# Attention of a transformer block: position tables and context of two heads at a time

## The chip, the cores and the metric

The kernel runs on one core of one Trainium2 chip. What counts is its device time in microseconds (us); a lower time is better. The core has five engines that run side by side and wait for each other by semaphores: TensorE (PE in the rows; its weight loads are PEld), VectorE (DVE), ScalarE (ACT), GpSimd (POOL) and SyncE (SP), which here only issues DMA transfers. 16 DMA engines move the data.

## The reference

The block takes x (16 batches, 512 positions, 256 features, fp32), normalises it, adds attention with relative positions, normalises again and adds a mixture of experts. The change concerns the attention alone, of which this is the core (16 heads of 16 features; t = 512, span 128):

```python
rel = jnp.arange(t)[None, :] - jnp.arange(t)[:, None]
rel_pos = jnp.clip(rel + ATT_SPAN, 0, 2 * ATT_SPAN - 1)
p2c_pos = jnp.clip(-rel + ATT_SPAN, 0, 2 * ATT_SPAN - 1)
scores = jnp.einsum('bhqd,bhkd->bhqk', Q, K) * scale
pos_key = (rel_emb @ Wpk.T + bpk).reshape(2 * ATT_SPAN, N_HEADS, D_K)
c2p = jnp.einsum('bhqd,shd->bhqs', Q, pos_key) * scale
c2p = jnp.take_along_axis(c2p, rel_pos[None, None, :, :], axis=-1)
pos_query = (rel_emb @ Wpq.T + bpq).reshape(2 * ATT_SPAN, N_HEADS, D_K)
p2c = jnp.einsum('bhkd,shd->bhks', K, pos_query) * scale
p2c = jnp.take_along_axis(p2c, p2c_pos[None, None, :, :], axis=-1)
scores = scores + c2p + jnp.swapaxes(p2c, -1, -2)
probs = jax.nn.softmax(scores, axis=-1)
ctx = jnp.einsum('bhqk,bhkd->bhqd', probs, V)
```

So every score needs two entries of position tables (256 positions wide): one table row belongs to the query (C), one to the key (P), and which entry is taken depends on the distance between the two.

## The kernel before

It runs in stages, one after the other: setup (modulation, and the tables' right-hand sides, called tabs), Q, K and V, attention (`build_attention`), then what follows. All arithmetic is fp32, some of it with split operands in the format fp32r.

Attention has one loop over the 16 batches (`turns`), with the 16 heads of a batch written out inside. A head has four tiles of 128 queries by 512 keys. For every head:

- generate (L889): TensorE makes the two tables, C into the bank b_C and P into b_P, for the four blocks of 128 positions, in two halves of two blocks. A product contracts the 64 rows of the head (a pair of heads shares the 128 rows of a slot `st`) and is 256 columns wide. VectorE copies b_C into genC (L843), ScalarE b_P into genP (L803).
- fix (L778): GpSimd adds a triangle of corrections to three of the four blocks of each table, with two operations for each table.
- write (L694): SP issues two transfers that store the tables in a scratch tensor of DRAM, in rows of 256 values with a pitch of 384.
- shear (L704): SP issues six transfers that read them back with a pitch one smaller, by which each row arrives shifted by its own distance. The two middle blocks of a table come in two transfers over 64 partitions each (320 positions to a row, 160 KB), the first and the last block together in one transfer over 128 partitions (256 positions to a row, 256 KB). The results are CS and PS.
- For each tile: score (L901) multiplies Q and K into a bank b_S and adds the transposed blocks of PS to it on TensorE; bias (L850) adds CS on VectorE and takes the row's maximum; exp (L810) runs on ScalarE; turn (L922) transposes the probabilities on TensorE into b_T; copy (L817) brings them to probsT on ScalarE; and the context product (L961) multiplies them with the values, accumulating into b_X over the four tiles of a head.

The context has two products at each tile, of 32 or 17 output rows, which go to two column groups of TensorE's array. The even head uses the output rows 0 to 63, the odd one 64 to 127. When both heads of a pair are done, VectorE copies b_X (L885).

The order is written out by hand. In step k, TensorE does the score of tile k + 6 (LEAD), the turn of tile k + 4 (TLEAD), sometimes half of a generate, and the context of tile k. VectorE and ScalarE follow the same steps. SP runs once for each head (L738 to L753): it waits until the tiles of head n are scored, loads head n + 6, issues the shears of head n + 3 and then the writes of head n + 4. A shear waits until the write of its own table has landed (L709) and until VectorE has used up the buffer it overwrites (L707). Tables and sheared tables have four buffers each (NB). At the start of the stage, four heads are generated and written and three are sheared before the loop. SP's one queue carries the head loads, shears, writes, the stores of the context (`store`) and the loads of the values (`load_vals`), in this order of issue.

## Time and profile before

| | |
|---|---|
| median of 3 runs | 4820.41 us (4815.45 to 4823.54) |
| the profiled execution's own time | 4819.55 us |
| its span, first to last instruction | 4817.7 us |
| TensorE, busy share of the span | 81% (3916.1 us) |
| VectorE / ScalarE / GpSimd | 56% / 51% / 49% |
| mean granted clock of TensorE | 0.873 of 2.4 GHz |
| moved by DMA | 1249.86 MB, mean 259 GB/s |

The span is the time between the first and the last instruction of the profiled execution; the execution's own time is a little more. A busy share is an average over stages with different limits, so that a stage has to be read by itself. The granted clock is 1.00 where TensorE runs at 2.4 GHz and 0.50 where it runs at 1.2 GHz.

### The profile page before, as it was taken

To read this page: it belongs to the slowest core of one execution; us is meant where nothing else is said; L and a number is where in the kernel's file an instruction comes from. 1 tells how busy PE (TensorE), PEld (TensorE's weight loads), DVE (VectorE), ACT (ScalarE), POOL (GpSimd) and SP (SyncE) were. 2 spreads that over 40 slices of the span, in tenths; PEclk is the share of its full clock that TensorE was granted. 3 is DMA by queue.
4 is the path that set the end of the run, shared out by engine and by line. 5 is a ranking of instruction groups with operands and counts; after the bars stand their busy time and mean duration, and the time that the engine had idled before them with its cause. 6 is when DMAs were issued, how large, how long until landed. Compare 5 with 4: busy or idle time off the path is not lost. (4 is left out here: it accounts for less than half of the span.)

```text
span 4817.7 us, 88331 instructions
## 1 busy us (share of the span) xinstructions
PE 3916.1 (81%) x23269; PEld 2799.7 (58%) x23269; DVE 2697.3 (56%) x6275; ACT 2458.4 (51%) x4398; POOL 2355.4 (49%) x2297
## 2 busy tenths in 40 slices
PE   6684999999999999999999956566536999999800
PEld 4563666556666566666556646555535877888600
DVE  3662444444444444444444446565535878888777
ACT  0342666656666666566666622211115877777600
POOL 0003434334434334343334307777774777777766
PEclk7895999989999999999999966666658999999955
DMA  4697999999999999999999954444477888888799
GB/s 128 210 316 226 269 280 278 275 273 273 281 280 277 280 273 280 279 278 281 275 274 282 276 166 157 160 169 169 161 275 258 281 272 275 280 279 281 257 388 407
DMA packets 826497, 1249.86 MB, mean 259 GB/s; under 512 B 77491, under 2 KB 661588, under 8 KB 817109
## 3 DMA queue, kind: packets, MB, share of 16 engines
q1 hardware_dynamic: 770980, 1081.34, 72.9%
q0 software_dynamic: 55296, 167.85, 8.7%
q10 hardware_dynamic: 176, 0.20, 0.0%
q8 instruction: 15, 0.25, 0.0%
q14 instruction: 30, 0.24, 0.0%
HBM read 680.95 MB, written 568.14 MB: 259 GB/s over the span
## 5 line engine op out<-in xcount | busy, mean ns | idle before, releaser
L858 DVE CUSTOM_DVE_ANT_0 at_scores<-at_bS,at_CS 128x512 f32<-128x512 f32 x1030 | 712.6, 692 | 1224.7 <-PE at_bS L917 1222.2
L814 ACT ACTIVATE at_probs<-at_scores,at_negmax 128x512 f32<-128x512 f32 x1030 | 744.2, 722 | 881.9 <-DVE at_negmax L858 877.7
L787 POOL TENSOR_TENSOR at_tri_val<-at_tri,at_genC 128x384 f32<-128x384 f32 x260 | 216.5, 833 | 1399.3 <-DVE at_genC L847 1399.1
L1764 POOL DMA_INDIRECT yk<-sx_y,sx_ids x640 | 669.4, 1046 | 298.7 <-issue 216.0
L961 PE MATMUL at_bX<-at_probsT,at_val 128*32 128x256 f32 (+1 forms) x4096 | 652.3, 397 | 4.6 <-ACT at_probsT L822 3.4
L926 PE MATMUL at_bT<-at_ident,at_probs 128*128 128x128 f32 x4112 | 636.1, 279 | 0.0
L1231 POOL DMA_INDIRECT rows<-po_hrow,po_idx x512 | 534.8, 1045 | 154.4 <-issue 150.1
L822 ACT ACTIVATE at_probsT<-at_bT 128x512 f32<-128x512 f32 x1028 | 598.7, 582 | 0.0
L917 PE MATMUL at_bS<-at_ident,at_PS 128*128 128x128 f32 x2575 | 522.0, 302 | 0.0
L926 PEld LDWEIGHTS at_bT<-at_ident,at_probs 128*128 128x128 f32 x4112 | 498.1, 144 | 0.4 <-issue 0.4
L913 PE MATMUL at_bS<-at_st 48*128 48x512 f32 (+3 forms) x1030 | 364.6, 354 | 45.2 <-DMA at_PS<-scrP 44.4
L847 DVE COPY at_genC<-at_bC 128x512 f32<-128x512 f32 x522 | 360.5, 691 | 38.9 <-POOL at_cx L775 18.2
L917 PEld LDWEIGHTS at_bS<-at_ident,at_PS 128*128 128x128 f32 x2575 | 270.2, 144 | 186.7 <-issue 120.8
L911 PEld LDWEIGHTS at_bS<-at_st 64*128 64x128 f32 x772 | 145.5, 188 | 337.0 <-issue 215.9
L807 ACT ACTIVATE at_genP<-at_bP 128x512 f32<-128x512 f32 x522 | 301.7, 578 | 53.5 <-PE at_bP L897 53.5
L897 PE MATMUL at_bC<-at_tab,at_st 64*128 64x256 f32 x1044 | 267.9, 337 | 44.7 <-DMA at_st<-stack 40.2
L911 PE MATMUL at_bS<-at_st 64*128 64x128 f32 (+2 forms) x772 | 303.4, 393 | 0.0
L1931 PE MATMUL sx_px<-sx_ident,sx_xr 128*128 128x128 f32 x1296 | 184.2, 282 | 143.7 <-DMA sx_xr<-rows 118.4
L913 PEld LDWEIGHTS at_bS<-at_st 48*128 48x128 f32 x1030 | 198.1, 192 | 157.9 <-issue 141.8
L792 POOL TENSOR_TENSOR at_genP<-at_genP,at_tri_val 128x384 f32<-128x384 f32 x260 | 260.0, 1000 | 20.4
L792 POOL TENSOR_TENSOR at_genC<-at_genC,at_tri_val 128x384 f32<-128x384 f32 x260 | 259.6, 998 | 20.4
L1845 DVE TENSOR_TENSOR sx_xlo<-sx_px,sx_xhi 128x512 fp32r<-128x512 f32 x324 | 208.0, 683 | 101.6 <-ACT sx_xhi L1791 94.5
(280 smaller groups left out, 7358.4 us busy)
## 6 DMA issues: line engine op xcount, KB each, us to landing
scrC<-at_genC SPq DMA_DIRECT2D x260, 512.0 KB, 4.9
scrP<-at_genP SPq DMA_DIRECT2D x260, 512.0 KB, 5.7
sx_xr<-rows SPq DMA_DIRECT2D x164, 640.0 KB, 5.1
at_CS<-scrC SPq DMA_DIRECT2D x518, 160.0 KB, 3.1
at_PS<-scrP SPq DMA_DIRECT2D x518, 160.0 KB, 3.8
fi_yk<-yk SPq DMA_DIRECT2D x18, 4096.0 KB, 19.7
at_CS<-scrC SPq DMA_DIRECT2D x259, 256.0 KB, 3.5
at_PS<-scrP SPq DMA_DIRECT2D x259, 256.0 KB, 4.4
```

The lines of the kernel that those rows point to most:

```text
L792: nc.gpsimd.tensor_tensor(gen[:, r, cols], gen[:, r, cols], tri_val[:, k, :, :], ALU.add).then_inc(fixed, 1)
L814: nc.scalar.activation(probs[t % 2][:, :], scores[t % 2][:, :], ACT.Exp, bias=negmax[:, qb:qb + 1], scale=-1.0).then_inc(exped, 1)
L822: nc.scalar.activation(probsT[n % 2][:, :, qb * P:(qb + 1) * P], b_T[tr % 2][:, :] .rearrange("p (k q) -> p k q", q=P), ACT.Copy).then_inc ...
L847: nc.vector.tensor_copy(genC[n % NB][:, 2 * half:2 * half + 2, :], b_C[:, :].rearrange("p (a s) -> p a s", a=2)).then_inc(c_out, 1)
L858: nc.vector.tensor_tensor_reduce(out=scores[t % 2][:, :], in0=b_S[t % 2][:, :], in1=CS[n % NB][:, qb, :], scale=-SCALE, scalar=BIG, op0=AL ...
L911: nc.tensor.matmul(b_S[t % 2][:, 0:qb * P], st[u][left, 0, q], st[u][left, 1, 0:qb * P], start=True, stop=True, skip_group_check=True)
L913: nc.tensor.matmul(b_S[t % 2][:, qb * P:T], st[u][right, 0, q], st[u][right, 1, qb * P:T], start=qb == 0, stop=True, skip_group_check=True)
L917: mm = nc.tensor.matmul(b_S[t % 2][:, kb * P:(kb + 1) * P], PS[n % NB][:, kb, q], ident[:, :], start=False, stop=True, is_transpose=True, ...
L926: mm = nc.tensor.transpose(b_T[tr % 2][:, kb * P:(kb + 1) * P], probs[tr % 2][:, kb * P:(kb + 1) * P], ident[:, :])
L961: mm = nc.tensor.matmul(b_X[pair % 2][r:r + rows, 0:2 * P], val[u][:, g, kb, DKS * h:DKS * h + rows], probsT[h][:, kb, w * 2 * P:(w + 1) * ...
L1231: nc.gpsimd.indirect_dma_start(d["rows"], bass.IndirectOffsetOnAxis(ap=idx[u][:, t, k:k + 1], axis=0), hrow[u][:, t, :], None).then_inc(sc ...
L1764: nc.gpsimd.indirect_dma_start(d["yk"], bass.IndirectOffsetOnAxis(ap=ids[j][:, t:t + 1], axis=0), y[j][:, t, :], None).then_inc(added[j % ...
```

## The change

The unit of the tables and of the context becomes a pair of heads instead of one head.

- The right-hand side of a generate holds both heads of a pair, with their values interleaved (position s of head h in column 2 s + h) and zeros where a head's row meets the other head's column. A product contracts 128 rows and is 512 columns wide, one for each block and table.
- The tables, the scratch tensors, CS, PS and the triangle are all interleaved in this way and twice as wide, with two buffers instead of four. What reads the sheared table of one head (`of_head`) reads every second element.
- A pair's C and P are written by two transfers (rows of 512 values). They are read back by twelve. The middle blocks of a table come in two transfers over 64 partitions as before, with rows twice as wide. The first block comes in two transfers over 64 partitions each, of 192 positions for the first half of the rows and 256 for the second, and the last block in two, of 256 and 192 positions.
- SP runs once for each pair: it waits until the tiles before pair p are scored, loads two heads, shears pair p + 1 and writes pair p + 2. Three pairs are generated ahead of the loop (AHEAD), two are written and one is sheared. Step k does the score of tile k + 10, the turn of tile k + 8 and, in the second four tiles of a pair, one block of a generate.
- The context runs at every second step, for both heads of the pair: four products, in four column groups. probsT has four buffers instead of two.
- Setup clears its table buffers on GpSimd and writes each table by two operations over 64 partitions with a step of two in place of one. The tabs are twice as large.

```diff
@@ setup, VectorE
-                    ins = nc.vector.scalar_tensor_tensor(
-                        out=tab[:, g % 2, i, :], in0=src, scalar=rmask[:, 2 * i + 1:2 * i + 2],
-                        in1=part[:, i, :].bitcast(F32), op0=ALU.mult, op1=ALU.add)
-                    link(ins)
+                    for h, r in enumerate((slice(0, P // 2), slice(P // 2, P))):
+                        ins = nc.vector.scalar_tensor_tensor(
+                            out=tab[r, g % 2, i, :].rearrange("p (s h) -> p s h", h=2)[:, :, h], in0=src[r, :],
+                            scalar=rmask[r, 2 * i + 1:2 * i + 2], in1=part[r, i, :].bitcast(F32),
+                            op0=ALU.mult, op1=ALU.add)
+                        link(ins)
@@ attention, sizes
-        NB = 4
+        NB = 2
         LOAD = 6
-        AHEAD = 4
-        SHEAR = 3
-        LEAD, TLEAD = TT + 2, TT
+        AHEAD = 3
+        WRITE = 2
+        PAIR = 2 * TT
+        LEAD, TLEAD = PAIR + 2, PAIR
...
-        PIECES = 3
+        PIECES = 6
...
+        def of_head(row, h):
+
+            return row.rearrange("p (k h) -> p k h", h=2)[:, :, h]
+
+        def next_block(t):
+
+            return (t // PAIR + AHEAD, t % PAIR - TT) if t % PAIR >= TT else None
...
-                    sp.dma_start(d[t][i, P:P + size].rearrange("(t p n) -> p t n", p=P, n=PITCH)[:, :, 0:S],
-                                 src[i][:, :, :]).then_inc(written[k][i], 16)
+                    sp.dma_start(d[t][i, 2 * P:2 * P + size].rearrange("(t p n) -> p t n", p=P, n=2 * PITCH)
+                                 [:, :, 0:2 * S], src[i][:, :, :]).then_inc(written[k][i], 16)
...
+                        sp.dma_start(bass.AP(b.tensor, b.offset + 2 * (T + r),
+                                             [list(b.ap[0]), [2 * (T + P), 2], [1, 2 * HALF]]),
+                                     bass.AP(a.tensor, a.offset + 2 * (P * PITCH + r * PITCH),
+                                             [[2 * (PITCH - 1), 64], [2 * P * PITCH, 2], [1, 2 * HALF]]))\
                             .then_inc(sheared[k][i], 16)
...
-                    b = dst[i][:, :, :]
-                    sp.dma_start(bass.AP(b.tensor, b.offset, [list(b.ap[0]), [3 * T + 2 * P, 2], [1, EDGE]]),
-                                 bass.AP(a.tensor, a.offset + P,
-                                         [[PITCH - 1, P], [3 * P * PITCH - P, 2], [1, EDGE]]))\
-                        .then_inc(sheared[k][i], 16)
+                    for blk, r, c0, n in ((0, 0, 0, EDGE - 64), (0, 64, 0, EDGE), (TT - 1, 0, 0, EDGE),
+                                          (TT - 1, 64, 64, EDGE - 64)):
+                        first = blk * P - P if blk else 0
+                        skip = 0 if blk else P
+                        b = dst[i][r:r + 64, :, :]
+                        sp.dma_start(bass.AP(b.tensor, b.offset + 2 * (blk * T + first + c0),
+                                             [list(b.ap[0]), [1, 2 * n]]),
+                                     bass.AP(a.tensor, a.offset + 2 * (blk * P * PITCH + r * (PITCH - 1) + skip + c0),
+                                             [[2 * (PITCH - 1), 64], [1, 2 * n]])).then_inc(sheared[k][i], 16)
@@ attention, SP's loop
-                for n in range(H):
-
-                    sp.wait_ge(scored, at(it * TILES + TT * (n + 1)))
-                    load_head(it, n + LOAD)
-                    shear(it, n + SHEAR)
-                    write(it, n + AHEAD)
+                for p in range(PAIRS):
+
+                    sp.wait_ge(scored, at(it * TILES + PAIR * p))
+                    for n in range(2 * p + LOAD, 2 * p + LOAD + 2):
+                        load_head(it, n)
+                    shear(it, p + 1)
+                    write(it, p + WRITE)
@@ attention, GpSimd
+                    both = [P, TT - 1, P, 2]
+                    nc.gpsimd.tensor_tensor(tri_val[:, k, :, :].rearrange("p t (s h) -> p t s h", h=2),
+                                            tri[:, k, :].rearrange("p (s h) -> p s h", h=2)
+                                            .unsqueeze(1).to_broadcast(both),
+                                            gen[:, r, 2 * c0:2 * c0 + 2].unsqueeze(2).to_broadcast(both),
                                             ALU.mult).then_inc(tri_made, 1)
@@ attention, VectorE and TensorE
-                    out=scores[t % 2][:, :], in0=b_S[t % 2][:, :], in1=CS[n % NB][:, qb, :],
+                    out=scores[t % 2][:, :], in0=b_S[t % 2][:, :], in1=of_head(CS[n // 2 % NB][:, qb, :], n % 2),
...
-                    for a in range(2):
-                        blk = 2 * half + a
-                        mm = nc.tensor.matmul(bank[:, a * S:(a + 1) * S], st[u][rows, k, blk * P:(blk + 1) * P],
-                                              tab[rows, n // 2 % PAIRS, k, :], start=True, stop=True)
-                    mm.then_inc(made, 1)
+                    nc.tensor.matmul(bank[:, :], st[p % (SLOTS // 2)][:, k, blk * P:(blk + 1) * P],
+                                     tab[:, p % PAIRS, k, :], start=True, stop=True).then_inc(made, 1)
...
-                    mm = nc.tensor.matmul(b_S[t % 2][:, kb * P:(kb + 1) * P], PS[n % NB][:, kb, q],
+                    mm = nc.tensor.matmul(b_S[t % 2][:, kb * P:(kb + 1) * P], of_head(PS[n // 2 % NB][:, kb, :], n % 2)[:, q],
                                           ident[:, :], start=False, stop=True, is_transpose=True,
                                           skip_group_check=True)
...
+                    if k % 2 == 0:
+                        pair, kb = k // PAIR, k % PAIR // 2
...
+                        for h in range(2):
+                            rows = DKS if h else 32
+                            for w in range(2):
+                                r = 64 * h + 32 * w
+                                mm = nc.tensor.matmul(b_X[pair % 2][r:r + rows, 0:2 * P],
+                                                      val[u][:, g, kb, DKS * h:DKS * h + rows],
+                                                      probsT[2 * (pair % 2) + h][:, kb, w * 2 * P:(w + 1) * 2 * P],
+                                                      start=kb == 0, stop=kb == TT - 1)
+                        mm.then_inc(summed, 1)
```

## Rows read from the trace of the kernel before

**Rows 1.** Windows: busy PE, PEld, DVE, ACT, POOL; clock, DMA, GB/s. Stage; calm stretch
```profile
441.24:2804.94 2363.70, 2327.25 (x14641) 1437.41 (x14641) 1115.84 (x2702) 1492.39 (x2572) 927.28 (x1024) 0.96 0.94 276
...
2500.00:2700.00 200.00, 197.47 (x1284) 122.15 (x1283) 98.06 (x237) 130.82 (x227) 80.36 (x89) 1.00 0.94 280
```

**Rows 2.** Windows of TensorE alone, 50 us at full clock
```profile
1550.00:1600.00 50.00, 49.93 (x329) 1.00 0.92 274
```

**Rows 3.** Waits of engines, 500 to 2700 (total us, times, longest)
```profile
PE at_bS L913 <- DMA at_PS<-scrP: 26.9, 33, 2.4
```

**Rows 4.** Waits of SP's queue, 500 to 2700
```profile
SPq L709 <- DMA scrC<-at_genC: 333.8, 144, 3.5
SPq L715 <- DMA scrC<-at_genC: 228.4, 73, 5.2
...
SPq L684 <- PE at_bS L917: 18.7, 24, 4.1
```

**Rows 5.** Timeline, weight loads of one head (start us, us, then idle before)
```profile
1504.01 0.18 PEld L913 LDWEIGHTS at_bS<-at_st 48*128 48x128 f32 x1 [0.42 <-issue]
...
1504.60 0.47 PEld L926 LDWEIGHTS at_bT<-at_ident,at_probs 128*128 128x128 f32 x4
...
1505.24 0.29 PEld L897 LDWEIGHTS at_bC<-at_tab,at_st 64*128 64x128 f32 x2 [0.17 <-issue]
...
1505.90 0.12 PEld L961 LDWEIGHTS at_bX<-at_probsT,at_val 128*17 128x17 f32 x4
...
1506.44 0.18 PEld L911 LDWEIGHTS at_bS<-at_st 64*128 64x128 f32 x1 [0.42 <-issue]
...
1512.77 0.18 PEld L913 LDWEIGHTS at_bS<-at_st 48*128 48x128 f32 x1 [0.41 <-issue]
```

**Rows 6.** Timeline, TensorE: products in one column group in setup, the context's in two
```profile
17.58 3.57 PE L319 MATMUL su_pa<-su_wmod,su_silu 128*16 128x512 f32 x4 [17.58 <-DVE su_silu L228]
...
1505.90 0.61 PE L961 MATMUL at_bX<-at_probsT,at_val 128*17 128x256 f32 x4
```

**Rows 7.** Groups by form, 500 to 2700 (busy us, mean ns of one)
```profile
L858 DVE CUSTOM_DVE_ANT_0 at_scores<-at_bS,at_CS 128x512 f32<-128x512 f32 x964 | 666.9, 692 | 1122.2 <-PE at_bS L917 1121.5 <-ACT at_probs L814 0.7
...
L961 PE MATMUL at_bX<-at_probsT,at_val 128*17 128x256 f32 x1924 | 302.8, 394 | 0.0
...
L917 PEld LDWEIGHTS at_bS<-at_ident,at_PS 128*128 128x128 f32 x2410 | 251.3, 143 | 173.3 <-issue 110.8
...
L792 POOL TENSOR_TENSOR at_genC<-at_genC,at_tri_val 128x384 f32<-128x384 f32 x241 | 240.7, 999 | 18.9
L787 POOL TENSOR_TENSOR at_tri_val<-at_tri,at_genP 128x384 f32<-128x384 f32 x241 | 200.7, 833 | 0.0
```

**Rows 8.** Timeline of SP's queue, one head
```profile
1500.56 1.23 SPq L715 DMA_DIRECT2D at_CS<-scrC  x2
...
1504.50 0.37 SPq L701 DMA_DIRECT2D scrC<-at_genC  x1
...
1509.91 1.23 SPq L715 DMA_DIRECT2D at_CS<-scrC  x2
```

**Rows 9.** Windows of TensorE: shears, their end, writes (last two columns: DMA share, GB/s)
```profile
1502.00:1505.00 3.00, 3.00 (x22) 1.00 0.89 258
...
1514.00:1516.00 2.00, 2.00 (x14) 1.00 0.87 182
1516.00:1518.00 2.00, 2.00 (x17) 1.00 1.09 382
```

**Rows 10.** A wait of TensorE in the timeline, and the window behind it
```profile
1022.78 0.49 PE L913 MATMUL at_bS<-at_st 48*128 48x512 f32 x1 [1.81 <-DMA at_PS<-scrP]
...
1023.20:1050.50 27.30, 27.30 (x103) 0.50 0.90 274
```

**Rows 11.** Setup's table op by form; DMA issue of the table's load (KB, us to landing)
```profile
L302 DVE SCALAR_TENSOR_TENSOR su_tab<-su_full,su_rmask,su_part 128x256 f32<-128x256 f32 x8 | 3.9, 484 | 0.3
...
at_tab<-tabs SPq DMA_DIRECT2D x1, 2048.0 KB, 10.4
```

More of the change, by code:

```diff
@@ L194, in _ @@
             nc.gpsimd.memset(one[:, :], 1.0).then_inc(zeroed, 1)
+            nc.gpsimd.memset(tab[:, :, :, :], 0.0).then_inc(tab_cleared, 1)
         @block.scalar
@@ L753, in _ @@
                         load_vals((it + 1) % TURNS, 0)
+            sp.wait_ge(scored, at(TURNS * TILES))
+            for n in range(LOAD, SLOTS):
+                load_head(TURNS, n)
+            shear(TURNS, 1)
             sp.wait_ge(paired, at(TURNS * PAIRS))
@@ L834, in _ @@
             with turns(act) as it:
-                for k, t, tr, g, half in steps():
+                for k, t, tr, new in steps():
                     exp(it, t)
-                    if half is not None:
-                        p_copy(it, g, half)
+                    if new:
+                        p_copy(it, *new)
                     copy(it, tr)
@@ L865, in _ @@
             dve.wait_ge(zeroed, 1)
-            for n in range(AHEAD):
-                for half in range(2):
-                    c_copy(0, n, half)
+            for p in range(AHEAD):
+                for blk in range(TT):
+                    c_copy(0, p, blk)
             for t in range(LEAD):
                 bias(0, t)
-                if t in before:
-                    c_copy(*before[t])
+                if next_block(t):
+                    c_copy(0, *next_block(t))
             with turns(dve) as it:
-                for k, t, tr, g, half in steps():
+                for k, t, tr, new in steps():
                     bias(it, t)
-                    if half is not None:
-                        c_copy(it, g, half)
+                    if new:
+                        c_copy(it, *new)
                     if k % (2 * TT) == 2 * TT - 1:
@@ L931, in _ @@
             pe.wait_ge(x_cleared, 2)
-            for n in range(AHEAD):
-                for half in range(2):
-                    generate(0, n, half)
+            for p in range(AHEAD):
+                for blk in range(TT):
+                    generate(0, p, blk)
             for t in range(LEAD):
                 score(0, t)
-                if t in before:
-                    generate(*before[t])
+                if next_block(t):
+                    generate(0, *next_block(t))
                 if t >= 2:
```

194 lines of the change are left out of this document (88 added, 106 removed).

## The prediction

> **What bounds the kernel now.** I read the windows of the attention stage first, then the waits of the engines and of SP's queue, then one head of the timeline, then the data rates. The stage takes 2363.7 us of the span of 4817.7, and nothing outside it changes but the setup of the tables and the loads ahead of it. Two resources are full at once: TensorE is busy 2327 us (98%), the 16 DMA engines 94% at 276 GB/s [rows 1]. The reader is to see that neither leads. TensorE waits for a sheared table 26.9 us in 2200 [rows 3]; SP's queue waits for its scratch writes 334 + 228 us, and only 18.7 us for the scores that pace it [rows 4]. So SP's chain (issue shears, issue writes, wait until they land) and TensorE's chain have nearly one length, and a gain on one alone is soon given back at the other. In calm stretches TensorE needs 8.76 us a head [rows 5]: 329 records in 50 us [rows 2], at 57 to a head (14,641 in the stage's 257.5 heads [rows 1]), gives 8.66. A pair is 17.4 us (17.3 to 17.5). The whole stage is 1030 tiles or 128.75 pairs in 2363.7: 18.36 a pair. The missing us is mostly the clock: a DMA wait of 1.81 us is followed by 27 us at 1.2 GHz, where 103 records pass in 27.3 us [rows 10], or 3.78 us a tile against 2.17, 1.74 times as long.
>
> **TensorE.** A pair has 8 tiles. In one tile [rows 5] the score takes 0.59, the turn 0.64, a generate 0.66, the context 0.54 (differences of starts, with each one's drain).
> Context: two column groups today, four records in 0.61 us [rows 6], each 0.39 long [rows 7]. In setup four records of one column group alone take 3.57 us, one after the other [rows 6]; here two records with two behind them fit in 0.61, so groups run beside each other and only the two passes of a product follow one another. Afterwards it is issued at every second tile with four groups. Bounds: all four abreast, 0.54 plus some 0.04 for four more weight loads (four take 0.12 [rows 5]), 0.58 for two tiles, saving 8 x 0.54 - 4 x 0.58 = 2.0 us a pair; or two at a time, with another pair of passes of 0.2 each (0.61 less one 0.39), 0.98, saving 0.4. I take 2.0, because nothing in the records tells group two from group three.
> Generate: before 16 products of 64x256 a pair, after 8 of 128x512, the same 4096 columns. Eight weight loads go, and the change from 128 rows to 64 ahead of each of the four generates, which shows as a gap of 0.17 us on the weight load [rows 5]. Between 0 and 0.24 x 4; I take 0.15 x 4 = 0.6.
> Score: same products. Its transposed tables are read with a step of two elements as weights. A load takes 143 ns [rows 7]; the step costs from nothing to a doubling, 20 x 0.14 = 2.8 us a pair. I take nothing, for no row shows a slower fp32 load, and keep 2.8 for the range.
> So TensorE's pair falls from 17.4 to 14.8 us (14.4 to 19.2).
>
> **The covers.** VectorE, ScalarE and GpSimd are busy 98, 131 and 80 of 200 us [rows 1], per 18.3 us 9.0, 12.0 and 7.3, with the same elements afterwards. ScalarE's is under 14.8; its copies of the P table now fall into four steps in a row, where 0.72 + 0.58 + 0.58 stand against TensorE's 0.59 + 0.64 + 0.5 + half of 0.58, 2.0: it fits narrowly. The bias op of 692 ns [rows 7] reads its table with a step of two: from nothing to doubled, 5.5 us a pair, which would make VectorE 14.5, still just covered; I take nothing. GpSimd's two ops on three 128-column blocks take 0.83 + 1.0 us a table, 7.3 us a pair [rows 7]; the new ones end in a run of two, from nothing to doubled. GpSimd idles over half its time [rows 1], so at 7.3 it hides; doubled, 14.6 stands level with TensorE and the P write goes out late.
>
> **DMA and SP.** Bytes of a pair: written 2.10 MB as before in half as many packets of 2 KB; read back 2.23 MB instead of 2.36 (the two corner quarters of 64 positions go); heads 0.43, values and context 0.14. Rates now [rows 9]: writes 382 GB/s, shears 258, and at their end 182. A head's shears fill what its period of 8.75 leaves beside 1.26 MB of writes and head at 380 (3.3 us): 5.4 us for 1.18 MB. In this is a lull: SP issues no shear until the write has landed, 1504.50 to 1509.91 [rows 8], and by then only the end of the second write and a head stand in the queue. Afterwards there is one such wait in a pair, not two, and behind it 1.05 MB of the P write and two heads. Bounds for the shears of a pair: 2.23 MB at 218 GB/s (1.18 MB in 5.4 us) 10.2 us; at 300, more than the best of these rows because the packets double, 7.4. I take 8.9. With 2.53 MB at 380 (6.6 us) and 0.14 MB (0.4 us) the DMA's pair is 15.9 us (14.4 to 17.2).
> SP issues 12 shears of some 0.61 us [rows 8], two heads of up to 1.2 and two writes of 0.37, 10.4 us, under the period. But SP starts a pair only when the pair before is scored: load heads, shear, then write. The P table lands some 2.3 + 7.3 + 2.5 = 12 us after that with an empty queue, and by then TensorE is 2.8 us short of needing it. Today it looks three heads ahead, then only one pair. Writes of the pair before that still stand in the queue eat this reserve.
>
> **The sum.** DMA 15.9 now leads TensorE 14.8, so TensorE waits up to 1.1 us a pair. A wait of 1.81 us was followed by half clock [rows 10] and one of 1.1 may be at times; for that I add 0.3: 16.2 us a pair, my estimate. The longer lead gives 1034 tiles, 129.25 pairs: 2094 us. Some 47 us at the start stay at half clock, 19 us as today. 2113 against 2364: -251.
> Added once: setup writes each table half as two ops of 0.48 us plus a link of 0.04 instead of one [rows 11], 16 more on a chain that ScalarE's next step waits for, +8. The table's load doubles from 2 MB landing in 10.4 us [rows 11]; VectorE waits for cleared buffers 2.5 us longer than that now, so of some 5 us more I count 4. The first pair has four serial blocks to copy instead of two (+3.3) and 12 shears ahead of the first score instead of 6 (+3.7). At the end two head writes no longer stand behind the last shear, -2. Together +17. Clearing the new setup table on GpSimd is hidden under the input loads, else 2 us.
> 4817.7 - 251 + 17 = 4584 of span; the profiled run took 1.9 us more (4819.55, median of the runs 4820.41): 4586.
>
> **The rivals.**
> A, TensorE leads after all: shears at 300 GB/s give a DMA pair of 14.4. Then 14.8 + 0.3 = 15.1, 1952 + 19 against 2364, -393, +17 and the 1.9: 4444. For it speaks the halved packet count and the lost lull; against it that no shear stretch of these rows runs over 258.
> B, the half rows. The edge blocks are today one transfer over 128 partitions, 256 KB; they become four over 64 of 96 and 128 KB, each issued for 0.6 us, so that a table's four need 2.4 us of SP for 0.46 MB. If every piece moves at 218 GB/s, shears take 10.2 and the pair 17.2; TensorE waits 2.4 us of it, as long as the longest wait of today [rows 3], and the clock falls often: 0.4 more, 17.6. 2275 + 19, -70, +17: 4767. The shears' tail of 182 GB/s speaks for it, the 258 against.
> The Trainium skill, SBUF — State Buffer, section "Door 1: The DMA port swizzle", says that a transfer over partitions 0 to 63 reaches 8 of 16 ports, at most some 218 GB/s; by that alone the shears of a pair would take 10.2 us, this rival. The trace half agrees: 258 in a stretch that mixes half and whole transfers.
> C, the four groups go two at a time: TensorE's pair 14.8 + 1.6 = 16.4, plus 0.3: 2158 + 19, +17: 4651. Only a count of starts in the records can tell.
> The Trainium skill, TensorE: Matmul & The Clock Gate, "Measured speedup vs the span model", has 2.38 times for three column tiles; four groups by that share (0.79 each) would take 4 x 0.54 / 3.17, about 0.7 us instead of 0.58, an estimate, 0.4 us a pair more, and the DMA would cover it. The trace shows two groups side by side and no row has three or four.
> D, slower, through the clock. With only one pair of reserve, a wait of 1.8 us sends TensorE to 1.2 GHz for 27 us, and each such stretch costs 27 x (1 - 1/1.74) = 11.5 us [rows 10]. At B's 17.2 it may recur each third pair: 14.8 + 3.8 + the waits between of 0.8 = 19.4 a pair, 2507 + 19 against 2364, +162, +17: 4999. It turns slower than before where a pair passes 18.0, one long stretch in 3.6 pairs ((18.0 - 14.8) into 11.5). The stepped reads at their upper bounds end there too (14.8 + 2.8 and more). Against it: after a half-clock stretch the queue has run empty, and several pairs follow without a wait; today 33 waits leave the stage's mean clock at 0.96 [rows 1, 3].
>
> **How the numbers follow.** Forecast (15.5 to 16.8 a pair, 4495 to 4665) 0.48; A 0.14; B 0.14; C 0.14; D 0.10. The range takes A's time and B's, not D's: 4440 to 4770; the likeliest's own is 4495 to 4665. Below it I leave 0.08, above 0.11. About 0.2%, 10 us, is what a measurement of this kernel can tell from none. Slower holds D less the part in which it stays just faster, 0.08; same 0.03; faster 0.89.
>
> **What would show it.** Context records: eight a step, four starting together, half the steps. Generate 128x512, pair of loads behind the turn without a gap. Weight loads of the table still 143 ns, bias 692, GpSimd 1.67 and 2.0 a table. A pair at 16.2 from the stage's windows, TensorE busy near 91%, DMA share 95% or more, TensorE's wait on the P table grown from 27 us to over 100; if that wait stays small, A holds; if the granted clock is under 0.85, D. I am wrong if the stage does not fall under 2300 us, or if ScalarE or VectorE becomes what TensorE waits for.

## The result, and the profile after

The changed kernel takes 4586.34 us (median of 4 runs, 4580.19 to 4595.08) against 4817.93 for the one before, a ratio of 0.9521 (95% interval 0.9499 to 0.9543). The forecast was 4586. The sum met the time, in part by luck: several of its terms were off and cancelled, and they are taken apart below.

The attention stage of the changed kernel, in the same view as [rows 1]: stretch, its length, busy time of PE, PEld, DVE, ACT and POOL with their counts, granted clock, DMA share, GB/s.
```profile
450.93:2566.10 2115.17, 2007.06 (x13641) 1312.07 (x13641) 1093.32 (x2708) 1500.68 (x2578) 839.01 (x512) 0.98 1.03 301
```
2115.2 us over 129.25 pairs are 16.36 us a pair; before it was 18.34 (2361.3 from the first score to the last context, over its 128.75). Outside the stage the first score comes 9.7 us later (450.93 against 441.24), and what follows the stage took 7 us more. The same kernel profiled once more had 4560.2 us of span: its first score came at 440.0, its stage took 2106.6 and the rest 2013.6, where the first profile has 450.9, 2115.2 and 2022.4. So each of the three parts scatters by 9 to 11 us from one profile to the next, and only the timed rounds carry the ratios.

What TensorE waited for, 600 to 2500 (total us, times, longest), as in [rows 3]:
```profile
PE at_bX L980 <- ACT at_probsT L847: 52.5, 116, 0.5
PE at_bC L919 <- DMA at_st<-stack: 33.5, 22, 2.6
PE at_bS L934 <- DMA at_PS<-scrP: 9.7, 29, 0.7
```
The wait for the P table, on which the forecast's argument hung, is smaller than before. In its place stand two others: once a pair the context waits for ScalarE's copy, and every fifth pair the generate waits for a head. SP's queue, same stretch, as in [rows 4] (those are of 500 to 2700):
```profile
SPq L699 <- PE at_bS L938: 478.8, 117, 9.8
SPq L730 <- DMA scrC<-at_genC: 109.3, 58, 2.9
SPq L724 <- DMA scrC<-at_genC: 61.6, 32, 3.1
```
Before, the queue waited 562 us for its scratch writes and 19 for scores in 2200. Now it waits 4.1 us a pair for scores (478.8 / 117) and 1.5 for the landing of writes. The 4.1 us are no slack of SP's chain: they pass while the C write is under way, and in 90 of 116 pairs (58 + 32) the shears must wait for its landing after that. One pair in the timeline of SP's queue, as in [rows 8]:
```profile
1560.28 1.26 SPq L730 DMA_DIRECT2D at_CS<-scrC  x2
...
1568.19 0.42 SPq L716 DMA_DIRECT2D scrC<-at_genC  x1
...
1575.97 1.26 SPq L730 DMA_DIRECT2D at_CS<-scrC  x2
```
From the first shear to the C write are 7.9 us of issues, from there to the next first shear 7.8. Over all pairs of 600 to 2500 the trace has 8.35 us from the C write to its landing, 0.1 from there to the first shear, and 7.9 to the next write: 16.4, the mean pair. So SP's chain (write, landing, shears, write) is closed in the changed kernel too. And the mean hides two kinds of pair. Every fourth one, whose C write is the first behind a store and a load of values (0.8 MB), takes 18.3 us from C write to C write, with 10.2 us to the landing; the other three take 15.7 with 7.7. Nearly all waits for heads fall 14 to 15 us behind such a store.

The calm pair in the timeline of TensorE, as in [rows 5, 6]:
```profile
1559.96 0.49 PE L934 MATMUL at_bS<-at_st 48*128 48x512 f32 x1
...
1561.26 0.63 PE L980 MATMUL at_bX<-at_probsT,at_val 128*32 128x256 f32 x8
1561.82 0.32 PE L932 MATMUL at_bS<-at_st 64*128 64x128 f32 x1
...
1565.22 0.63 PE L980 MATMUL at_bX<-at_probsT,at_val 128*32 128x256 f32 x8 [0.42 <-ACT at_probsT L847]
...
1575.56 0.49 PE L934 MATMUL at_bS<-at_st 48*128 48x512 f32 x1
```
Eight context records take 0.63 us where four took 0.61, and the next score starts 0.56 after them: all four column groups run abreast. From score to score the pair is 15.60 us (1559.96 to 1575.56), not 14.8. The groups by form, 500 to 2500, as in [rows 7], show one reason:
```profile
L882 DVE CUSTOM_DVE_ANT_0 at_scores<-at_bS,at_CS 128x512 f32<-128x512 f32 x978 | 688.1, 704 | 915.2 <-PE at_bS L938 908.5 <-ACT at_probs L839 6.7
...
L938 PEld LDWEIGHTS at_bS<-at_ident,at_PS 128*128 128x128 f32 x2447 | 369.0, 207 | 173.5 <-issue 108.4
...
L818 POOL TENSOR_TENSOR at_genC<-at_genC,at_tri_val 128x768 f32<-128x768 f32 x123 | 224.7, 1827 | 9.6
```
A weight load of every second fp32 element is 207 ns, not 143. The stepped read of VectorE's bias costs 12 ns (704 against 692), and GpSimd's op over twice the columns 1.83 us where two of 1.00 would be 2.0.

The DMA issues of 600 to 2500 (count, KB each, median us to landing):
```profile
DMA packets 299274, 575.02 MB, mean 303 GB/s; under 512 B 29931, under 2 KB 59627, under 8 KB 299274
...
scrC<-at_genC SPq DMA_DIRECT2D x116, 1024.0 KB, 7.9
```
116 pairs in 1900 us are 16.4 a pair; 575.02 MB over 116 are 4.96 MB. The mean rate rose from 277 GB/s in the same stretch of the kernel before to 303.

### The profile page after: what moved, and what is told of

It is laid out like the page before. It is cut to its first block and busy times, and to the rows that moved or that the text cites. A ratio compares the mean times of both kernels' runs of the same rounds, so it can differ in the third digit from the quotient of the medians.

```text
span 4588.5 us, 84666 instructions
## 1 busy us (share of the span) xinstructions
PE 3600.3 (78%) x22270; PEld 2673.5 (58%) x22270; DVE 2685.5 (59%) x6305; ACT 2472.4 (54%) x4412; POOL 2274.3 (50%) x1778
## 5 line engine op out<-in xcount | busy, mean ns | idle before, releaser
L882 DVE CUSTOM_DVE_ANT_0 at_scores<-at_bS,at_CS 128x512 f32<-128x512 f32 x1034 | 727.3, 703 | 986.9 <-PE at_bS L938 976.8
L812 POOL TENSOR_TENSOR at_tri_val<-at_tri,at_genC 128x768 f32<-128x768 f32 x131 | 193.3, 1476 | 1264.0 <-DVE at_genC L872 1263.9
L938 PE MATMUL at_bS<-at_ident,at_PS 128*128 128x128 f32 x2585 | 592.5, 328 | 0.0
L938 PEld LDWEIGHTS at_bS<-at_ident,at_PS 128*128 128x128 f32 x2585 | 390.2, 207 | 184.3 <-issue 116.1
L980 PE MATMUL at_bX<-at_probsT,at_val 128*32 128x256 f32 (+1 forms) x4096 | 325.0, 392 | 57.9 <-ACT at_probsT L847 57.9
L919 PE MATMUL at_bC<-at_tab,at_st 128*128 128x512 f32 x528 | 264.0, 500 | 85.8 <-DMA at_st<-stack 81.4
L1949 PEld LDWEIGHTS sx_px<-sx_ident,sx_xr 128*128 128x128 f32 x1296 | 143.6, 143 | 182.7 <-issue 113.2
L1850 ACT ACTIVATE sx_y<-sx_py,sx_weight 128x256 f32<-128x256 f32 x640 | 248.3, 470 | 0.0
```

Source lines behind the costliest of these rows:

```text
L882: nc.vector.tensor_tensor_reduce(out=scores[t % 2][:, :], in0=b_S[t % 2][:, :], in1=of_head(CS[n // 2 % NB][:, qb, :], n % 2), scale=-SCAL ...
L938: mm = nc.tensor.matmul(b_S[t % 2][:, kb * P:(kb + 1) * P], of_head(PS[n // 2 % NB][:, kb, :], n % 2)[:, q], ident[:, :], start=False, sto ...
L980: mm = nc.tensor.matmul(b_X[pair % 2][r:r + rows, 0:2 * P], val[u][:, g, kb, DKS * h:DKS * h + rows], probsT[2 * (pair % 2) + h][:, kb, w ...
L1949: mm = nc.tensor.transpose(p_x[c][:, t * P:(t + 1) * P], xr[j][:, t, c * P:(c + 1) * P], ident[:, :])
```

## The experiments

Every ratio is to the kernel before, in runs on the same chip, with its 95% interval. After the result I held this theory: TensorE leads the changed kernel (15.6 us a pair, SP waits for it), and what the mean pair has on top is lost to late heads. Its rival was the forecast's: the DMA engines lead. Stage times are from the first score to the last context of each profile. The runs come from three chips, and one of them (experiments 3, 5, the four full edges and the quarter rows) takes 4784.7 us for the kernel before where the others take 4815.8 and 4822.4; so a stage time of it lies some us below what another chip would show.

**1. One thing less for TensorE.** The weights of the table's product are read from neighbouring elements:
```diff
-of_head(PS[n // 2 % NB][:, kb, :], n % 2)[:, q],
+PS[n // 2 % NB][:, kb, n % 2 * T:n % 2 * T + T][:, q],
```


> The changed kernel, but the matmul that adds the position table to the scores reads its weights from neighbouring elements instead of every second one; same buffers, waits and transfers. The scores then hold other table values. Theory 1 (TensorE leads; a load of stepped fp32 weights costs 207 ns instead of 143 and a score part of that): the load is back at 143 ns, 0.54 us a pair, 129 pairs, -70: 4500 to 4535 us. Theory 2 (the DMA engines lead): loads of 143 ns, but the time stays at 4575 to 4600.


Measured 4582.8 us, 0.950 (0.947 to 0.953). The edit did what it says; the group by form of 600 to 2500:
```profile
L938 PEld LDWEIGHTS at_bS<-at_ident,at_PS 128*128 128x128 f32 x2328 | 242.6, 143 | 166.3 <-issue 104.9
```
But the time stayed, and the waits of TensorE in the same stretch tell why:
```profile
PE at_bX L980 <- ACT at_probsT L847: 63.0, 117, 0.7
PE at_bC L919 <- DMA at_st<-stack: 58.0, 31, 2.5
PE at_bS L934 <- DMA at_PS<-scrP: 22.5, 50, 0.8
```
The three waits grew from 95.7 to 143.5 us, 0.41 us a pair, and took most of the 0.54; the stage's mean clock went from 0.98 to 0.97, which may be the rest. Theory 1 falls: what TensorE saves, the waits give back.

**2. The context alone back to two groups.**
```diff
-                    if k % 2 == 0:
+                    if True:
...
-                        for h in range(2):
+                        for h in (k % 2,):
```


> The changed kernel, but the context takes one head in each step again, two column groups at a time, twice as many starts; everything else is as changed. Theory 1 (TensorE leads, and four groups run abreast): the 2.0 to 2.1 us a pair come back, 129 pairs, +260, less what the waits for heads give back, 4780 to 4850 us. Theory 2 (the DMA engines lead at 15.9 us or more and TensorE has slack): only part shows, 4586 to 4680.


Measured 4705.2 us, 0.9764 (0.9734 to 0.9795), between the two theories. The stage:
```profile
445.20:2680.70 2235.50, 2234.71 (x13648) 1345.77 (x13650) 1087.91 (x2710) 1496.97 (x2580) 838.99 (x512) 1.00 0.99 285
```
Here TensorE does lead: busy 2234.7 of 2235.5, clock 1.00, not one wait of it in the list. Its pair is 17.30. Since the changed kernel's mean is 16.36, of TensorE's saving only 0.94 us a pair, 121 us, reaches the time.

**3. Fewer bytes.** Of the P table two of four blocks are written:
```diff
-                                 [:, :, 0:2 * S], src[i][:, :, :])
+                                 [:, 0:TT - 2 * k, 0:2 * S], src[i][:, 0:TT - 2 * k, :])
```


> The changed kernel, but of the P table only the first two of four blocks are written to scratch; all of it is still read back, so the scores hold old values in two blocks. 0.52 MB less a pair, 4.43 instead of 4.96 MB, at 303 GB/s 14.6 us instead of 16.4. Theory 1 (the DMA engines lead by bytes): the lead passes to TensorE, 15.6 us a pair against 16.4 to 16.6, clock near 1, no waits for heads: 4460 to 4495 us. Theory 2 (latency of the chain write, shear, score leads, not the rate): the write lands only 1.3 us sooner, and the wait for heads stays: 4560 to 4590.


Measured 4488.1 us on a chip that runs the kernel before in 4784.7; the ratio 0.9373 (0.9342 to 0.9403) is the number to use: 71 us less than the changed kernel. As ratios, theory 1 had 0.926 to 0.933 and theory 2 0.946 to 0.953; theory 1 is the nearer, and its signs came (clock near 1, no waits for heads). The stage in the windows:
```profile
444.42:2461.40 2016.98, 1958.45 (x13637) 1287.31 (x13641) 1088.71 (x2708) 1496.55 (x2578) 838.27 (x512) 1.00 1.01 282
```
And all that TensorE waited for in it, from 600 on:
```profile
PE at_bX L980 <- ACT at_probsT L847: 53.9, 119, 0.5
```
The waits for heads and for the P table are gone from the list, the clock is 1.00, and the pair is 15.61, the calm pair from end to end. So this is TensorE's floor, and what the changed kernel has above it (0.55 us a pair by the ratio, 0.75 by the stages of two chips) goes with the bytes written. The DMA share still reads 1.01 here, with the DMA not leading: a share near 1 doesn't show that the engines set the pace. The rate fell with the bytes, to 282 GB/s against 301.

**4. More bytes, and the shape of the edge transfers.** First the edges in four transfers of all 256 positions:
```diff
-((0, 0, 0, EDGE - 64), (0, 64, 0, EDGE), (TT - 1, 0, 0, EDGE), (TT - 1, 64, 64, EDGE - 64))
+((0, 0, 0, EDGE), (0, 64, 0, EDGE), (TT - 1, 0, 0, EDGE), (TT - 1, 64, 0, EDGE))
```


> The changed kernel, its first and last block still in four transfers over 64 partitions, but all of 256 positions: the bytes of the one whole transfer in the shape of the four. Theory 1 (the whole transfer's +141 us were bytes): 0.13 MB more a pair at 303 GB/s is 0.43 us a pair, 129 pairs, 4640 us, and if each byte of a shear costs more than the mean (2.0 KB packets at 97 ns, 15 to 21 bytes a ns an engine) 4630 to 4660. Theory 2 (they were mostly bytes plus a later landing of the writes behind a bigger last transfer): 4640 here, and the other 90 us belong to the shape. Theory 3 (all bytes, through waits and the clock): 4700 to 4730, like the one whole transfer.


Measured 4646.7 us, 0.9705 (0.9673 to 0.9738): +89 us, 0.69 us a pair, for 0.13 MB a pair (3% of the bytes), which at 303 GB/s would be 0.43. As a ratio, theories 1 and 2 (0.963 to 0.967) are too low and theory 3 (0.976 to 0.982) is too high. The pair is 16.77 (stage 2168.1). Then one transfer over 128 partitions, as the kernel before has it:
```diff
-                    for blk, r, c0, n in ((0, 0, 0, EDGE - 64), (0, 64, 0, EDGE), (TT - 1, 0, 0, EDGE),
...
+                    b = dst[i][:, :, :]
+                    sp.dma_start(bass.AP(b.tensor, b.offset,
+                                         [list(b.ap[0]), [2 * (3 * T + 2 * P), 2], [1, 2 * EDGE]]),
+                                 bass.AP(a.tensor, a.offset + 2 * P,
+                                         [[2 * (PITCH - 1), P], [2 * (3 * P * PITCH - P), 2], [1, 2 * EDGE]]))\
+                        .then_inc(sheared[k][i], 16)
```


> The changed kernel, but a table's first and last block come back in one transfer over 128 partitions, 256 positions each (three transfers a table instead of six, 2.36 MB read back a pair instead of 2.23). Theory 1 (TensorE leads in the changed kernel, the DMA engines have slack): no change, 4575 to 4600 us against 4586. Theory 2 (the half rows are what the DMA and SP pay, the forecast's rival B): the shears get shorter by up to 1 us a pair, 129 pairs, so 4460 to 4540. Theory 3 (the forecast: the DMA engines lead by bytes, 15.9 us a pair): 0.13 MB more a pair at 300 GB/s is 0.4 us a pair, 4625 to 4650.


Measured 4727.1 us, 0.9798 (0.9766 to 0.9829): +133 us, 45 more than the same bytes in four pieces. All three theories missed; the half rows don't cost, they pay twice. The timeline of SP's queue:
```profile
1504.46 1.23 SPq L730 DMA_DIRECT2D at_CS<-scrC  x2
...
1508.47 1.17 SPq L716 DMA_DIRECT2D scrC<-at_genC  x1
```
The wait of TensorE, 600 to 2500:
```profile
PE at_bS L931 <- DMA at_PS<-scrP: 77.7, 72, 2.5
```
Two DMA issues (count, KB, us to landing) of the same stretch:
```profile
scrC<-at_genC SPq DMA_DIRECT2D x108, 1024.0 KB, 12.4
...
at_PS<-scrP SPq DMA_DIRECT2D x216, 320.0 KB, 9.0
```
SP has six fewer issues a pair and sends the next write 4.0 us after the first shear (1504.46 to 1508.47), 4.8 in the mean; in the changed kernel it is 7.9. The megabyte then shares the engines with the shears that TensorE waits for: they land after 9.0 us, not 6.3, the wait for the P table is 77.7, not 9.7, and the stage's clock falls to 0.94. The write itself lands after 12.4 us, not 7.9, so that SP's chain grows by more than the issues saved: 12.7 and 4.8 in the mean are 17.5, the pair of this run (stage 2259.7). The mean rate is down to 291 GB/s. The rows agree with this, but no run moved the write's issue alone.

**5. The head earlier.** The first head of a pair is loaded in the middle of the pair that frees its place:
```diff
-                    for n in range(2 * p + LOAD, 2 * p + LOAD + 2):
-                        load_head(it, n)
+                    load_head(it, 2 * p + LOAD + 1)
...
                     write(it, p + WRITE)
+                    sp.wait_ge(scored, at(it * TILES + PAIR * p + TT))
+                    load_head(it, 2 * p + LOAD + 2)
```


> The changed kernel, but a pair's first head is loaded in the middle of the pair that frees its place and the second at its end, so the two no longer stand side by side ahead of the shears, and the first lands some 8 us sooner. Theory 1 (now: the 16 DMA engines lead by bytes, 4.96 MB a pair at 303 GB/s, 16.4 us, and TensorE's wait falls wherever the queue runs late): no gain, 4565 to 4600 us; the wait for heads shrinks and that for the sheared P table grows. Theory 2 (TensorE leads at 15.6 us a pair and loses the rest to heads that stand too late in the queue, and to the clock after it): the waits for heads and most half-clock stretches go, 0.6 to 1.0 us a pair, 4460 to 4510.


Measured 4560.5 us, 0.9525 (0.9492 to 0.9558), the changed kernel's own ratio. The waits for heads are 29.5 us instead of 33.5. It gives nothing, as theory 1 has it; but the wait for the P table did not grow either (6.1 us), which that theory had wrong.

**6. The context alone, in the kernel before.** Scores ten steps ahead instead of six, four buffers of turned probabilities, context as changed, everything else as before:
```diff
-        LEAD, TLEAD = TT + 2, TT
+        LEAD, TLEAD = PAIR + 2, PAIR
...
-        probsT = [sb(f"at_probsT{i}", [P, TT, T]) for i in range(2)]
+        probsT = [sb(f"at_probsT{i}", [P, TT, T]) for i in range(4)]
```


> The kernel before, with tables by head as they were, and only the context changed: both heads of a pair together in every second step, four column groups, so the scores run ten steps ahead instead of six and there are four buffers of turned probabilities. Theory 1 (before, SP's chain and the DMA engines are nearly as long as TensorE's): TensorE's pair falls from 17.4 to 15.4 us, but the pair is held at some 17.3 by the DMA (4.96 MB at 277 to 300 GB/s, 16.5 to 17.9), so most of the gain is given back: 4680 to 4780 us, with waits of TensorE for the sheared table of over 100 us. Theory 2 (TensorE alone bounds the kernel before): the whole 2.0 us a pair, -258: 4550 to 4600 us, and the pairing of the tables gave nothing.


Measured 4874.2 us, 1.0105 (1.0073 to 1.0137): 1% slower than the kernel before. Nothing is left of TensorE's 2 us, and both theories miss the time, though TensorE's wait for the P table is the over 100 us of theory 1 (105.2 in 600 to 2400). The clock of the stage is 0.87, and SP's queue has no row of a wait for scores at all. Then the same with half of the P writes left out, 0.52 MB a pair less:
```diff
-                                 src[i][:, :, :]).then_inc(written[k][i], 16)
+                                 src[i][:, 0:TT - 2 * k, :]).then_inc(written[k][i], 16)
```


> The kernel before with the four-group context alone, and of the P table only two of four blocks written to scratch (all read back, so the scores hold old values there): 0.52 MB less a pair of heads. With all writes this kernel was 1% slower than the one before. Theory 1 (the context's gain was lost because the DMA engines led and TensorE's waits took its clock down to 0.87 in the stage): with the DMA relieved TensorE runs near full clock at 15.4 to 16.2 us a pair, under the 17.4 that TensorE needed before, and the kernel takes 4500 to 4620 us, 0.935 to 0.96. Theory 2 (the longer lead or the four-group context is itself slower in this kernel): 4750 to 4880, 0.985 or more, clock still under 0.95.


Measured 4829.4 us, 1.0026 (1.0008 to 1.0044). Its stage:
```profile
430.09:2802.30 2372.21, 2196.14 (x14669) 1472.38 (x14673) 1110.24 (x2709) 1486.06 (x2578) 927.70 (x1024) 0.88 0.85 248
```
The waits of SP's queue, 600 to 2400:
```profile
SPq L710 <- DMA scrC<-at_genC: 296.4, 129, 4.4
SPq L716 <- DMA scrC<-at_genC: 175.5, 61, 4.9
```
The landing of its C writes:
```profile
scrC<-at_genC SPq DMA_DIRECT2D x195, 512.0 KB, 4.8
```
Theory 1 fails. Theory 2's numbers came, but its reason (the longer lead, or the four-group context in this kernel) was not taken apart by any run; the trace points elsewhere. The DMA engines have room (248 GB/s), TensorE idles and runs at 0.88, and yet the pair is 18.35. What is full is SP's serial chain, once for each head; for 190 of 195 heads the shears waited for the landing (129 + 61). From a C write to its landing 4.8 us, then the head's six shears (3.9 us from the first shear to the next C write in [rows 8]), then the next write: 8.7 us a head, 17.4 a pair; a store and values every fourth pair add 0.5, and long issues (below) another 0.5. That is the pair. The P write isn't in that chain, and making it smaller moved the pair by 0.4 us (from 18.75). It is this chain that the pairing of the tables shortens: one landing a pair (7.9 us) and 7.9 us of issues, 15.8. That it leads here is read from the traces; no run shortened it alone in this kernel.

Why it is even 1% slower than before is seen in the trace of the one with all writes. Its DMA queue for instructions, 600 to 2400 (packets, MB, share):
```profile
q8 instruction: 108, 1.77, 0.4%
```
Its timeline of SP's queue:
```profile
1506.86 1.24 SPq L716 DMA_DIRECT2D at_CS<-scrC  x2
...
1517.34 1.95 SPq L716 DMA_DIRECT2D at_PS<-scrP  x2
```
There are 108 packets of instructions in the stretch, about one a pair, where the kernel before has none, and 85 of 1147 shear issues take over 0.7 us (0.60 otherwise), 54 us in all or 0.56 a pair. That times 129 is 72 us against 58 measured. Which engine fetched, and that the fetches cause the long issues, no run isolated.

**7. Both sides at once.** Middle blocks in four transfers of 32 rows and 288 positions, 0.13 MB less a pair:
```diff
-                    for half in range(2):
-                        r = 64 * half
+                    for quarter in range(4):
+                        r = 32 * quarter
...
-[1, 2 * HALF]
+[1, 2 * (HALF - 32)]
```


> The changed kernel, but the two middle blocks of a table come back in four transfers of 32 rows and 288 positions instead of two of 64 rows and 320: eight transfers a table instead of six, 0.13 MB less a pair (2.6%). Theory 1 (the DMA engines lead by bytes): 0.43 us a pair, 129 pairs, -55: 4520 to 4545 us. Theory 2 (many small issues cost: SP issues 16 shears of 0.62 us a pair instead of 12, +2.5 us ahead of the P write, or few partitions reach few ports): 4590 to 4700, with the P table late.


Measured 4552.2 us, 0.9498 (0.9451 to 0.9546): 11 us less than the changed kernel where theory 1 had 55, and not told from none, as the interval is 46 us wide. It lies between the two theories. The profiled stage is 2073.2 us against 2084.8 in experiment 5, on the same chip. The smaller packets moved at 300 GB/s instead of 303, and SP's 16 issues take 8.8 us instead of 7.9 (rows in the last section). Then together with the context one step later, so that ScalarE's copy is done:
```diff
-                    if k % 2 == 0:
+                    if k % 2:
...
-                            pe.wait_ge(copied, at(it * TILES + k + PAIR))
+                            pe.wait_ge(copied, at(it * TILES + pair * PAIR + PAIR))
```


> The changed kernel with two edits together: middle blocks in four transfers of 32 rows (0.13 MB less a pair) and the context one step later, in the odd steps, so that TensorE no longer waits about 0.45 us a pair for ScalarE's copy. Theory 1 (DMA engines at 16.0 to 16.4 us a pair lead, TensorE follows at 15.6 to 15.7): TensorE's half gives nothing by itself, the bytes up to 0.4 us a pair, so 0.3 to 0.5 us a pair together and 0.940 to 0.945 of the kernel before. Theory 2 (after the smaller transfers TensorE leads): 0.45 us a pair more than quarters alone gave (0.9498), 0.936 to 0.940. Theory 3: a DMA rate that falls with the smaller packets eats it all: 0.949 to 0.954.


Measured 4536.5 us, 0.9417 (0.9391 to 0.9443), in theory 1's range. What the later context has of this is open: by ratios on two chips 0.8 points, by the profiled stages of the two chips (2073.2 in both) nothing. And with the earlier head of experiment 5:


> The same with the first head of a pair also loaded in the middle of the pair before. Theory 1 (bytes lead): as without it, within 0.003 of the ratio of the run beside it. Theory 2 (waits for heads set the clock and the rest): 0.006 to 0.01 less.


Measured 4519.2 us, 0.9380 (0.9354 to 0.9406). Beside both ran the changed kernel as their measure:


> The changed kernel itself, as the measure for the three beside it on this chip: 0.950 to 0.954 of the kernel before by every theory.


Measured 4587.9 us, 0.9533 (0.9507 to 0.9559). So the three small edits together give 69 us or 1.5% over the changed kernel, the fastest version here that leaves nothing out, and the wait for ScalarE's copy is gone. The stage:
```profile
450.58:2510.30 2059.72, 2009.04 (x13646) 1317.31 (x13650) 1121.30 (x2710) 1502.16 (x2580) 840.32 (x512) 0.98 1.03 301
```
What TensorE waited for, 600 to 2400:
```profile
PE at_bC L919 <- DMA at_st<-stack: 42.0, 35, 2.4
PE at_bS L934 <- DMA at_PS<-scrP: 0.6, 3, 0.2
```
The step from 0.9417 to 0.9380 lies between the two theories and at the edge of the intervals, and by the earlier head alone nothing was gained; the profiled stage is 13 us shorter. That waits for heads matter once the bytes are down is likely, not shown.

## Why the prediction was right in its sum, and where its steps were not

**What bounds before.** "Neither leads, and a gain on one alone is soon given back at the other" held and was too weak. With the context alone the kernel was 1.0105, with the tables paired alone 0.9764, with both 0.9521. The tables had to come first, because SP's chain of a head (8.7 us) is as long as TensorE's and stays when TensorE's gets shorter. The lull that the forecast named as a matter of DMA rate was, by the traces, the chain itself: half a P write less moved the pair by 0.4 us.

**TensorE, 17.4 to 14.8: failed, 15.6.** The context's term held: eight records in 0.63 us, 2.1 us a pair. Generate held: 0.7 for 0.6. The stepped weights were taken at nothing "for no row shows a slower fp32 load" and cost 64 ns each; a score's start to the next moves by 0.06 to 0.08, +0.54 us a pair. That is a bound (0 to 2.8) in which the end was picked without a row for it. (The upper end of the range, 19.2, is summed with the generate's 0.6; with its own lower bound of 0 it is 19.8.) And a wait was not named at all: the context now starts right behind the turn of its step and finds the copy of the last one unfinished, 0.45 us a pair; "it fits narrowly" looked at ScalarE's throughput, not at who stands behind its last copy. 17.4 - 2.1 - 0.7 + 0.54 + 0.45 = 15.6. Net of that wait the two-group run confirms the context: 17.30 against 15.61.

**The DMA leads at 15.9: right in kind, held by experiments 1, 3 and 4.** The pair of the steady part was 16.4 against the forecast 16.2 with its share for the clock. By bytes 4.96 MB at 303 GB/s is 16.4; I had 4.90 MB and 308. The rate fits further: with 5.09 MB (four full edges) it is 303 GB/s and 16.8 us, with 4.83 (quarter rows) 300 and 16.0. The whole edges don't fit it: 5.09 MB, but 291 GB/s and 17.5 us, as long as SP's chain is there. Whether the rate of the engines or the landing of the write in SP's chain sets the pair is not separated: every edit of bytes moved both, and a landing takes longer where more bytes are under way.

**Where the wait falls: failed.** Over 100 us were forecast on the P table; it has 9.7 in 1900. What there is stands at the generate, on heads (33.5), and at the context (52.5): SP loads heads after the store and the values, 0.8 MB in front of them, and the generate that needs them comes four steps later. The price through the clock stayed small. Behind the longest wait, of 2.6 us, 40 records pass in 8.35 us:
```profile
1549.65:1558.00 8.35, 8.35 (x40) 5.22 (x40) 3.47 (x7) 4.33 (x8) 0.00 (x0) 0.60 1.06 309
```
That is a clock of 0.60. At full clock a pair of 106 records takes 15.6 us, 40 of them 5.9, so the stretch cost 2.5 us beside the wait. Waits for heads, most of them shorter, come in 22 of 116 pairs.

**The test "if that wait stays small, A holds": failed.** It stayed small, SP waited for scores, the calm pair was TensorE's, and still A (TensorE leads, 4444 us) did not hold. TensorE was busy 95% of the stage (91% forecast), and the DMA share of 103% can't tell the leads apart: experiment 3 reads 101% with TensorE leading.

**One-off costs, +17: the table's load and the first pair held, setup failed.** The first generate came 3.8 us later against the kernel before (forecast 4), the first score 5.9 us after that (7.0). In the second profile all of this starts 11 us earlier, but the steps are the same: from the issue of the table's load to the first generate 15.5 us (15.9 in the first, 10.9 before), from there to the first score 35.5 (35.4, and 29.5 before). Setup's doubled ops cost nothing: they are there, 1.00 us for two instead of 0.48, but VectorE waited 3.35 us for ScalarE's next input each time and now waits 2.33. The changed kernel:
```profile
101.15 1.00 DVE L307 SCALAR_TENSOR_TENSOR su_tab<-su_full,su_rmask,su_part 64x256 f32<-64x256 f32 x2
...
106.14 1.13 DVE L288 TENSOR_SCALAR su_delta<-su_raw 128x256 f32<-128x256 f32 x3 [2.33 <-ACT su_raw L208]
```
What ScalarE waited for, 90 to 135:
```profile
ACT su_raw L208 <- PE su_pt L354: 36.1, 4, 9.0
```
The step that failed is "on a chain that ScalarE's next step waits for": ScalarE waited for TensorE there, not for the table op, and the wait is 36.1 us in the kernel before too.

**How the sum came out.** The start took 9.7 us more, where 19 were forecast; the stage fell by 246, where 251 were forecast; and what follows it took 7 us more by scatter, where 2 less were forecast. These add up to 5 us over the forecast span (4588.5 against 4584). Inside the stage the terms cancelled as well: the half clock at its start lasted some 19 us (clock 0.61 from 450 to 475), not 47, and cost about 8 us instead of 19, while a steady pair took 16.4 instead of 16.2, 23 us over the stage. That the median meets the forecast to the microsecond (4586.34 against 4586) is luck.

**The rivals.** B (half rows, 4767): false, with the sign turned; whole rows cost 45 us more at equal bytes. While SP issues the shears of the calm pair, all of them over 64 partitions, the core moves (windows of TensorE; last two columns DMA share, GB/s):
```profile
1562.00:1564.00 2.00, 2.00 (x13) 1.00 0.99 230
1564.00:1566.00 2.00, 1.57 (x16) 1.00 1.07 235
1566.00:1568.00 2.00, 2.00 (x13) 1.00 1.07 273
```
That is 246 GB/s in the mean, not B's 218; the stage's 301 holds the writes over 128 partitions too. The Trainium skill, SBUF — State Buffer, section "Door 1: The DMA port swizzle", gives a transfer over partitions 0 to 63 half the ports, at most some 218 GB/s. This trace has more where several such transfers of both halves run side by side. C (two at a time, 4651): false, 0.63 us for eight records; four groups took 0.56 us from their start to the start of the next work where two took 0.54. The Trainium skill, TensorE: Matmul & The Clock Gate, "Measured speedup vs the span model", has 2.38 times for three column tiles. The cost forecast from that share, 0.7 us, did not show: the 0.56 measured here decides. D (slower, through the clock): not in this kernel, clock 0.98; but in experiment 6 a TensorE faster than SP's chain did run at 0.87, and that kernel was 1% slower than before.

## What to carry to other kernels

Where two chains are of one length, find which of the edits touches the leading one, and price the other only above it: the edit that saves TensorE 2 us a pair cost 1% alone and brought 2.5% behind the paired tables. A serial chain of issue, landing, issue was shortened here by doing more in one turn of it, and hardly by fewer bytes outside it. A wait in a queue is slack only if nothing else on the same chain is under way during it. And of a step that is moved, ask which input it now finds only just being made.

## What the runs showed of the hardware

A load of 128x128 fp32 weights with a step of two elements takes 207 ns against 143 (changed kernel and experiment 1, which differ in this alone). Four column groups of up to 32 rows do twice the context of two in the same time (0.63 us against 0.61). The DMA moved 303 GB/s with most packets of 1.5 to 2.5 KB, against 277 with most of 1.0 and 1.3 KB in the kernel before; SP's chain differs between the two as well. Packets that only shears have are the dear ones: by the packet records of the changed kernel's trace, 600 to 2500, 2560 bytes took 177 ns in the mean and 1536 bytes 99, 14 and 16 bytes a ns on an engine, and 2048 bytes, writes for the most part, 97, 21 a ns. An issue of a shear over 64 partitions holds SP for 0.63 us (1.26 for two at 1560.28), over 32 for 0.43 to 0.50, as in experiment 7:
```profile
1502.10 1.72 SPq L730 DMA_DIRECT2D at_CS<-scrC  x4
...
1506.30 1.99 SPq L730 DMA_DIRECT2D at_PS<-scrP  x4
...
1510.88 0.46 SPq L716 DMA_DIRECT2D scrC<-at_genC  x1
```
From the first shear to the C write are 8.8 us there (1502.10 to 1510.88).
